# The prologue of a token-choosing attention and expert kernel, in another order

## The diff under test

On DVE the statistics of the first three batches come before the clearing of memory; the three operations on `gamma`, `beta` and `w` come inside the first of them. The bias rows (ACT and DVE) come before the norm and projections of batch 0. On POOL `hn_make(0)` moves ahead of `scatter(1)`. `prep_ready` is now raised before `hn_make(0)`, and the constants behind `scatter(1)` raise `consts_ready` instead, for which DVE waits ahead of `hnT_lo(0)` and PE ahead of the batches.

```diff
 # POOL (hn_make is defined further up, unchanged)
             ch.link(pool.memset(lg[:], 0.0))
+            pool.sem_inc(prep_ready, 1)
+            hn_make(0)
             scatter(1)
             ch.link(pool.memset(ones[:], 1.0))
...
             ch.link(pool.iota(idc[:], pattern=[[TILE, 3]], base=0, channel_multiplier=1,
                               allow_small_or_imprecise_dtypes=True))
-            pool.sem_inc(prep_ready, 1)
+            pool.sem_inc(consts_ready, 1)
             scatter(2)
...
-            hn_make(0)
             pool.wait_ge(w_loaded, 32)
             pool.wait_ge(qs_ready, 1)
             q_scaled(0, 0)
 # ACT
             act.wait_ge(prep_ready, 2)
-            hnT_out(0)
-            q_out(0)
-            k_out(0, 0)
             for row in BL_ROWS:
                 ins = nc.scalar.activation(qh[row:row + 1, 3, :]..., blr[row:row + 1, :]..., ACT.Copy)
             ins.then_inc(bl_hi, 1)
+            hnT_out(0)
+            q_out(0)
+            k_out(0, 0)
             for j in range(2):
                 q_hi(0, 0, j)
 # PE
             pe.wait_ge(place_ready, AHEAD)
+            pe.wait_ge(consts_ready, 2)
 # DVE
             dve.sem_inc(pos_used, 1)
-            (memsets of vp, prob, qh, kT; prep_ready)
             ch = Chain(dve, dve_prep, 0)
-            dve.wait_ge(tok_loaded, 16)
-            (c1, c0, gw)
...
             for s in range(AHEAD):
                 row_stats(s)
                 row_means(s)
+                if s == 0:
+                    dve.wait_ge(tok_loaded, 16)
+                    (c1, c0, gw)
                 row_dots(s)
+            (memsets of vp, prob, qh, kT; prep_ready)
             dve.wait_ge(consts_ready, 1)
             choose(0)
...
             dve.wait_ge(prep_ready, 2)
-            hnT_lo(0)
-            k_lo(0, 0)
-            v_out(0, 0)
             dve.wait_ge(bl_hi, 1)
             low = BL_ROWS[1]
             dve.tensor_tensor(qh[low:low + 1, 3, :]..., blr[low:low + 1, :]..., qh[low:low + 1, 3, :]..., ALU.subtract).then_inc(bl_ready, 1)
+            dve.wait_ge(consts_ready, 2)
+            hnT_lo(0)
+            k_lo(0, 0)
+            v_out(0, 0)
             for j in range(2):
                 q_lo(0, 0, j)
...
-            dve.wait_ge(consts_ready, 2)
+            dve.wait_ge(consts_ready, 3)
```

More of the change, by code:

```diff
@@ L575, in scatter, with hn_make @@
                                             in_=xr[:, s % X_RING, t, :], in_offset=None).then_inc(scattered[s % X_RING], 16)
+            def hn_make(b):
+                wait(pool, hnT_psum, b)
+                wait_apart(pool, x_in_loaded, 32 * b + 32, pool_passed)
+                for t in range(3):
+                    n = SIZES[t]
+                    for to, of in ((slice(0, C), slice(0, C)), (slice(C, DUP), slice(CA, C))):
+                        ins = pool.tensor_scalar(hn[0:n, t, to], x_in[0:n, t, of], x_in[0:n, t, C:C + 1], x_in[0:n, t, C + 1:C + 2],
+                                                 ALU.subtract, ALU.mult)
+                ins.then_inc(hn_ready, 1)
+                pool.wait_ge(hn_ready, b + 1)
             for s in range(AHEAD):
@@ L627, in later_consts @@
                 pool.sem_inc(consts_ready, 1)
[L629 to L639, removed]
             def q_scaled(b, g):
@@ L1196, in _ @@
             dve.sem_inc(pos_used, 1)
-            dve.memset(vp[:], 0.0)
-            dve.memset(prob[:], 0.0)
-            dve.memset(qh[CB:CA, 3, :].bitcast(F32), 0.0)
             ch = Chain(dve, dve_prep, 0)
[L1201 to L1208, removed]
             gamma, beta, tok_w, tok_b = (tokp[:, columns(TOK, n)] for n in TOK)
-            dve.wait_ge(tok_loaded, 16)
-            ch.link(dve.scalar_tensor_tensor(out=junk[:, 0, 0:C], in0=beta, scalar=1.0, in1=tok_w, op0=ALU.mult, op1=ALU.mult, accum_out=c1[:]))
-            ch.link(dve.tensor_tensor(c0[:], c1[:], tok_b, ALU.add))
-            ch.link(dve.tensor_tensor(gw[:], gamma, tok_w, ALU.mult))
             stat_c = Chain(dve, dve_stat, 3 * TPP - 1)
@@ L1451, in _ @@
                 row_means(s)
-                row_dots(s)
+                if s == 0:
+                    dve.wait_ge(tok_loaded, 16)
+                    ch.link(dve.scalar_tensor_tensor(out=junk[:, 0, 0:C], in0=beta, scalar=1.0, in1=tok_w, op0=ALU.mult, op1=ALU.mult, accum_out=c1[:]))
+                    ch.link(dve.tensor_tensor(c0[:], c1[:], tok_b, ALU.add))
+                    ch.link(dve.tensor_tensor(gw[:], gamma, tok_w, ALU.mult))
+                row_dots(s)
+            dve.memset(vp[:], 0.0)
+            dve.memset(prob[:], 0.0)
+            dve.memset(qh[CB:CA, 3, :].bitcast(F32), 0.0)
+            ch.mark(dve.memset(kT[CB:CA, :].bitcast(F32), 0.0))
+            ch.sync()
+            dve.memset(prob[96:128, :, 0:KEEP], 1.0)
+            for parity in range(2):
+                at = (4 * parity + 3) * KEEP
+                for row in BL_ROWS:
+                    ins = dve.memset(kT[row:row + 1, at:at + KEEP].bitcast(F32), 1.0)
+            ins.then_inc(prep_ready, 1)
             dve.wait_ge(consts_ready, 1)
```

## The program it belongs to

```python
# x: (32, 375, 192) f32
xn = (x - mu) * rsqrt(var + 1e-5) * gamma + beta
scores = einsum('bnd,d->bn', xn, w) + b[0]
_, idx = top_k(scores, 262)                        # 0.7 of 375
h = take_along_axis(x, idx[..., None], axis=1)
# attention: 12 heads of 16; heads are mixed before and after softmax
q, k, v = split(layernorm(h) @ w_qkv + b_qkv)
a = softmax(mix(q * 0.25 @ k.T, w_l) + b_l)
h = h + (mix(a, w_w) + b_w) @ v @ w_proj + b_proj
# two of 8 experts for each row
h = h + moe(layernorm(h))
```

## Where the time went without the edit

| what | before |
|---|---|
| median of the runs | 2722.06 us |
| the profiled execution | 2730.56 us, its span 2728.8 us |
| PE busy | 2510.2 us (92%) |
| chain that ended last | PE 66%, ACT 12%, DVE 9%, issue 6%, POOL 5%, DMA 2% |
| first score product (PE L1001) | starts at 75.02 us |
| PE busy from 0 to 75 us | 11.84 us |
| PE busy from 75 to 130 us | 43.88 of 55 us |
| PE busy from 130 to 185 us | 52.79 of 55 us |

### One profiled run, no edit

The page is one execution under the profiler, slowest core; times in us unless marked ns, Lnnn a source line. Parts: engine busy times, 40 slices in busy tenths (PEclk is TensorE's granted clock), DMA queues, the critical chain, the costliest instruction groups (busy, mean ns, idle before and its releaser), DMA issues.

```text
span 2728.8 us, 70483 instructions
## 1 busy us (share of the span) xinstructions
PE 2510.2 (92%) x21633; PEld 2275.8 (83%) x21634; DVE 1566.6 (57%) x5115; ACT 1658.2 (61%) x4906; POOL 1697.2 (62%) x2063
## 2 busy tenths in 40 slices
PE   1799999999999999999999999919999999999998
PEld 1688888888888888888888889818888888888887
DVE  4576777777677777777777775552333333333332
ACT  1677777777787777877777777743333333333333
POOL 5667777777777777777777775434444444444444
PEclk9899999999999999999999999969999999999999
DMA  2111111111111111111111110082222222222222
GB/s 62 34 27 26 30 28 30 32 25 35 26 30 28 31 29 27 34 27 31 27 32 28 24 26 15 19 263 35 38 36 36 36 37 37 35 36 37 37 37 29
DMA packets 124203, 101.73 MB, mean 37 GB/s; under 512 B 48309, under 2 KB 113013, under 8 KB 123826
## 3 DMA queue, kind: packets, MB, share of 16 engines
q0 software_dynamic: 41856, 41.42, 9.2%
q1 hardware_dynamic: 82098, 57.12, 8.6%
HBM read 59.15 MB, written 39.05 MB: 36 GB/s over the span
## 4 chain that ended last, share of the span: by engine, by line
PE 66%; ACT 12%; DVE 9%; issue 6%; POOL 5%; DMA 2%; ACTq 0%; POOLq 0%; SPq 0%; DVEq 0%
PE bank L1146 18%; PE bank L1001 11%; PE bank L1012 10%; PE bank L1162 10%; PE bank L1026 5%; ACT prob L829 4%; PE bank L1036 3%; PE bank L1155 3%; PE bank L979 3%; ACT qh L824 2%; ACT wz L835 2%; DVE parts L1236 2%; POOL n L684 2%; ACT pT L843 2%; DVE qh L1273 2%
## 5 line engine op out<-in xcount | busy, mean ns | idle before, releaser
L1001 PE MATMUL bank<-kT,qh 128*120 128x262 f32 x4320 | 738.5, 301 | 8.0 <-DVE qh L1273 8.0
L1012 PE MATMUL bank<-wz,prob 121*88 121x120 f32 x5184 | 686.4, 268 | 38.4 <-ACT wz L835 33.4
L1012 PEld LDWEIGHTS bank<-wz,prob 121*88 121x88 f32 x5184 | 589.1, 158 | 72.6 <-ACT wz L835 71.4
L1001 PEld LDWEIGHTS bank<-kT,qh 128*120 128x120 f32 x4320 | 573.6, 185 | 42.8 <-issue 42.6
L843 ACT ACTIVATE pT<-bank 88x360 f32<-88x360 f32 (+1 forms) x864 | 400.6, 464 | 322.8 <-PE bank L1012 321.0
L1297 DVE TENSOR_REDUCE nmax<-bank 120x1 f32<-120x262 f32 x864 | 367.3, 425 | 329.0 <-PE bank L1001 320.6
L923 ACT ACTIVATE sg<-bank 128x256 f32<-128x256 f32 x414 | 158.6, 383 | 522.6 <-PE bank L1146 522.6
L1146 PE MATMUL bank<-wgu,x_hi 128*128 x1242 | 465.1, 429 | 1.4 <-DVE x_lo L1519 1.4
L647 POOL TENSOR_TENSOR q_full<-qs,late 128x840 f32<-128x840 f32 (+1 forms) x256 | 401.3, 1589 | 74.6 <-DVE qh L1273 45.6
L829 ACT ACTIVATE prob<-bank,nmax 120x262 f32<-120x262 f32 x864 | 406.4, 470 | 44.4 <-DVE nmax L1297 43.1
L756 POOL DMA_INDIRECT out<-yo,to_row x138 | 220.9, 1601 | 332.6 <-DVE yo L1532 295.3
(11 more groups left out here) (171 smaller groups left out, 3492.4 us busy)
## 6 DMA issues: line engine op xcount, KB each, us to landing
xr<-x SPq DMA_DIRECT2D x32, 281.2 KB
wgu<-WgT SPq DMA_DIRECT2D x8, 768.0 KB, 12.3
wgu<-WuT SPq DMA_DIRECT2D x8, 768.0 KB, 14.5
wd<-WdT SPq DMA_DIRECT2D x1, 4608.0 KB, 29.0
x_in<-xs SPq DMA_DIRECT2D x32, 133.4 KB
x_res<-xs SPq DMA_DIRECT2D x32, 132.0 KB
out<-hres SPq DMA_DIRECT2D x32, 132.0 KB
n_rows<-n SPq DMA_DIRECT2D x32, 132.0 KB
```

What stands on the lines that cost most here:

```text
L1001: ins = pe.matmul(score_bank(r)[0:ROWS, 0:KEEP], qh[:, q, ROWS * r:ROWS * r + ROWS], kT[:, (4 * odd + k) * KEEP:(4 * odd + k + 1) * KEEP], ...
L1012: ins = pe.matmul(turned_bank(b, r)[0:TILE, H * n * t:H * n * (t + 1)].rearrange("p (h q) -> p h q", h=H), prob[0:ROWS + 1, (b * RT + r) % ...
```

## On the chip

The edit hardly moved the run time (+0.22%).

The changed kernel is slower: 2729.64 us median (22 runs) against 2723.97 us (22 runs of the kernel before), ratio 1.0022, 95% interval 1.0015 to 1.0029, or 4 to 8 us.

A forecast was written before the change was run, and what follows sets the result against it. PE, nearly always busy from its score rows' start at 75.02 us, sets the time; that start 5.5 us earlier, then waiting for batch 1's norm, leaves about 3 to 4 us off 2722: 2718 us, range 2711 to 2725.

The forecast's parts named there:

- this mechanism: DVE prologue: clearing behind the statistics ends near 28 us; places of batch 0 near 32, POOL's sending about 3 us later.
- this half: Prologue up to POOL's scaling: norm of batch 0 comes earlier, but DVE's next step stays near 55 us, scaling about 60.
- the landing of the third batch's rows: DMA loads at program start: about 1.8 MB up to these rows, landed at about 13.3 us by the rates.
- the norm of batch 0: POOL prologue: runs from about 43 to 47.5 us, against 48.52 to 53.2 before.
- the norm of batch 1: Prologue: took 8.89 us against 4.67 beside a busier DVE; with less beside it, ends near 74 us instead of 76.2.
- the landing of `x_in`: Load ahead of the norm of batch 0: estimated 3.4 us, after 6.9 us from POOL's sending to the load.
- the early norm of batch 0: POOL prologue: starts at about 43 us against 48.52, yet brings nothing, as DVE waits for constants and POOL for the third sending.
- the bias rows would leave the path to the first score row: ACT's 5.81 us and DVE's 3.69 us move into idle time; first score row near 69.5 us, 5.5 us earlier.
- The way to a slower end: Prologue: clearing lands later still, sending of batch 0 and POOL's queue slip by 7 us or more; 2727 us.

## Looking back

### Why the prediction was wrong

**The main cause.** Clearing memory was moved behind the statistics. At the start of the program DVE had little else to do, because the rows come by DMA: the first batch's were there at 6.59 us, the third's at 16.52. Before, the 12 us of clearing (1.42 to 13.39 us) filled that time. After, they ran from 19.43 to 31.41 us, straight in front of the ranking of batch 0, for which POOL had its scores ready at 23.26. The start of ranking went from 22.53 to 31.44 us and POOL's first sending of rows from 29.25 to 36.39. With this move alone the old kernel took 2734.90 us (ratio 1.0032, interval 1.0018 to 1.0046), and its first score product was 7.73 us later. With clearing put back first and the other two moves kept, the ratio was 0.9999 (0.9988 to 1.0010), and POOL's scaling of the queries, the first score product and PE's turning of batch 1 were each 6.51 us earlier than in the changed kernel.

**The step that failed.** The prediction had this mechanism, but mis-sized it. It put the end of the third batch's statistics near 16 us, the places of batch 0 near 32, the first sending near 32.6 (3 us later than before), and said of this half that it "brings about nothing". Measured: 19.0, 35.3 and 36.39 us, 7.1 us later. The term that was mis-sized is the landing of the third batch's rows, taken as 13.3 us from the summed DMA rate, as if the loads came one after the other. They were usable at 16.5 us. In the kernel after the rates of the first 80 us, in slices of 2 us, are:

```profile
GB/s 0 36 112 182 255 164 234 117 62 0 0 0 0 0 4 0 0 0 0 56 61 30 99 97 53 0 0 0 14 72 60 33 102 158 100 0 0 0 0 0
```

By 14 us they sum to 1.97 MB, more than the 1.84 MB of all loads up to and including the third batch's (three of 281.2 KB, one of 281.7, one of 672.0, at 1024 bytes). The rate tells how much has come, not whose. The trace's packets tell whose: in the first 20 us only rows of `x` come in packets of 768 bytes, and only the `late` weights, issued behind the third batch, in packets of 3776. At 13.3 us, 755 of the 1125 rows of the three batches had come, so 5 of the third batch's 375; the last came at 16.0. Of the 128 `late` packets, 88 had come before 14 us. The trace of the kernel before shows the same 755 rows at 13.3 us. The first 20 us of the kernel after in slices of 0.5 us (busy share of the 16 DMA engines in tenths, then the rate) show at what pace a load of rows moves alone, from 13.5 to 15.5 us:

```profile
DMA  0000021333333596999733697933333332000000
GB/s 0 0 0 0 0 15 35 94 97 115 117 120 131 151 200 248 376 226 241 177 78 115 183 279 307 389 121 118 112 115 112 127 128 113 8 0 0 0 0 0
```

It keeps about 5 of the 16 engines busy (on average 4.9 of its packets are under way) and moves at 112 to 118 GB/s, while the summed rate from 10 to 14 us, 164 and 234 GB/s, is that of several loads together. The Trainium skill ("DMA: Bandwidth & Descriptors", section "Two DMAs through the same engine are not ordered") says that nothing orders DMAs across the 16 engines. This trace agrees: those 88 packets of a load issued later came ahead of nearly all of the third batch's rows. The landing is not all of the delay: DVE was busy with the second batch, whose rows it had waited for until 12.39 us, up to 14.88, so that rows at 13.3 us would not have ended its statistics at 16 either; of the 3 us, 1.64 are its wait for the third batch's rows.

**The second miss.** The prediction counted the norm of batch 0 at its old 4.67 us while it moved the bias rows beside it. It took 7.44 us next to DVE's 3.73 us bias operation, and 8.02 us in the old kernel with the bias rows alone moved; with the norm alone moved it stayed at 4.67. The prediction knew the effect, and used it for the norm of batch 1 only. With the sending 3.8 us, the landing of `x_in` 0.8 us (4.2 from issue to norm, for 3.4) and the norm 2.8 us later than forecast, the sum is 7.4 us, and about that, 7 us, was missed: POOL's scaling was forecast near 60 us and came at 67.04, the first score product near 69.5 and came at 76.54, the end of batch 1's norm near 74 and came at 80.88.

**What was right.** That the early norm of batch 0 would hardly show in the time: the sendings of batches 1 and 2 moved behind it on POOL. With that move alone the first score product came 3.2 us earlier, but the ratio was 1.0003 (0.9990 to 1.0015). That the bias rows would leave the path to the first score row: the gap from scaling to the first score product fell from 15.1 to 9.5 us. Their worth was wrong: moved alone they made the first score product 1.8 us earlier and PE's turning of batch 1 0.2 us later, ratio 0.9997 (0.9987 to 1.0007), for the 3 to 4 us forecast. The way to a slower end that the prediction named, clearing that lands later still and sending that slips by 7 us or more, is the one that came, at 2729.64 instead of 2727 us.

**What stays open.** The prologue's loss, followed to where DVE writes the places of batch 3 (121.39 us for 118.81), is 2.6 us, and PE's turning of batch 1 is 3.6 us late; the time went up by 4 to 8 us. A straight line for the granted clock, fitted through all 97 runs of the six kernels that have a clock on record, leaves 3.4 us (2.5 to 4.3) for the change. That is about what the prologue lost. Whether the rest is the clock of the runs, or comes of timing the change and the single moves beside different runs of the kernel before, was not settled. In the two profiled executions the lead changes with the granted clock: up to 141.7 us it averaged 0.94 before and 0.98 after, and by batch 2 the kernel after had caught up (ACT copies its turned rows, `hnT`, at 141.60 us against 141.77); by batch 7 it was 2.84 us behind, by batch 31 2.51.

### What to carry to other kernels

At a program's start, put work that needs no input (clearing, constants) ahead of the work that waits for loads: there it fills time that the engine would spend waiting, while behind the loads it holds back the next link of the chain if that runs on the same engine (12 us of clearing delayed POOL's first sending by 7.1 us). Don't take a load's landing from a summed rate: see from the sizes of the packets whose data comes when. When work is moved into another engine's idle time, look at what runs beside it there: the 3.7 us of bias row cost POOL's norm about 3 us.

### What the runs showed of the hardware

A DVE operation on one partition stretches a POOL operation as much as a wide one does. The six operations of the norm took 4.67 us alone, and 7.44, 7.99 and 8.02 us beside DVE's 1x3240 `TENSOR_TENSOR` of 3.73, 3.53 and 3.85 us. The norm of batch 1 took 8.89 us beside 3.69 + 2.06 us of such DVE work, the second part of it 128 partitions wide, and 6.47 us beside 1.96 of the wide kind alone. The stretch falls on few operations: in the kernel after, on the fourth of the six alone, which began at 50.04 us and took 3.34 us for 0.57, ending 0.4 us after DVE's operation (49.20 to 52.93 us). The Trainium skill ("SBUF — State Buffer", section "SBUF: two separate sides") says that a DVE operation with two SBUF inputs and a GpSimd operation that reads SBUF exclude each other for a whole instruction. The runs agree: the stretch of 2.8 to 3.4 us is nearly DVE's whole operation. DVE's clearing showed nothing of the kind: POOL's third score chain took 3.48 us beside it and 3.49 us in the kernel before, though its operations are only three columns wide.

The granted clock moves the time of one kernel by more than this change does. The kernel with clearing put back took 2718.94 us in a run with a mean granted clock of 0.986 and 2731.18 at 0.978. In the profiled executions the clock from 75 to 130 us was 0.84 before and 0.94 after; columns: window, its length, busy us (instructions) of PE, weight loads, DVE, ACT and POOL, clock, DMA share, GB/s. First the kernel before, then the kernel after:

```profile
75.00:130.00 55.00, 43.88 (x341) 40.00 (x342) 30.00 (x85) 34.54 (x101) 36.27 (x50) 0.84 0.12 35
```

```profile
75.00:130.00 55.00, 42.04 (x342) 38.25 (x343) 31.47 (x87) 34.42 (x101) 38.89 (x52) 0.94 0.10 32
```

The granted clock stood at one of its two levels at a time, 2.4 or 1.2 GHz: in the kernel before at 1.00 of full speed from 0 to 75 us, at 0.50 from 119.5 to 129.5, and at 1.00 again from 130 to 185. Five score products of a row took 1.45 us at 125.92 us of the kernel before and 0.88 us at 129.89. In both kernels, and with clearing put back first, the clock was at 0.50 within 2 us of the end of PE's 2.5 us wait for the places of batch 3 (120.23, 122.80 and 116.30 us). It fell at other places too, in the kernel before after a wait of 3.05 us that ended at 104.49 (five score products took 1.43 us at 106.61). That the waits bring it about was not tested.
